# Attention and experts on eight cores: three bulk loads moved in the queues

## The edit

The load of the value embeddings leaves SyncE's queue, where it stood behind `q2rep[1]`, and goes to GpSimd's queue, where it waits for `q2rep[0]`. The up and gate loads no longer wait for the value embeddings, only for `k_spread` and `q2rep[1]`. The load of the down weights is issued right behind the first split, without a wait for `y2_back[0]`, and their split follows the second split, without a wait for `x1_done`.

```diff
             spread_q(1)
-            sp.dma_start(evw[:, :, :, :, :].rearrange("p b j r d -> p (b j r d)"), evrows).then_inc(ev_in, 16)
             load_xb(0)
...
+            pool.wait_ge(q2rep_in[0], 16)
+            pool.dma_start(evw[:, :, :, :, :].rearrange("p b j r d -> p (b j r d)"), evrows).then_inc(ev_in, 16)
             pool.wait_ge(k_spread_in, 4 * 16)
             pool.wait_ge(q2rep_in[1], 16)
-            pool.wait_ge(ev_in, 16)
             for w in range(2):
                 load_weights(w, Wup[:, w, :, :].rearrange("p e i -> p (e i)"))
...
             split_weights(0, wuph[:, 0, :, :].rearrange("p e i -> p (e i)"),
                           wupl[:, 0, :, :].rearrange("p e i -> p (e i)"))
+            load_weights(2, Wdn.rearrange("p e a c -> p (e a c)"))
             pool.wait_ge(router_in, 3 * 16)
...
             split_weights(1, wuph[:, 1, :, :].rearrange("p e i -> p (e i)"),
                           wupl[:, 1, :, :].rearrange("p e i -> p (e i)"))
 
-            pool.wait_ge(y2_back[0], 4 * 16)
-            load_weights(2, Wdn.rearrange("p e a c -> p (e a c)"))
-            pool.wait_ge(x1_done, 2)
             split_weights(2, wdnh[:, :, :, :].rearrange("p e a c -> p (e a c)"),
                           wdnl[:, :, :, :].rearrange("p e a c -> p (e a c)"))
```

## The computation

```python
# attention: x is (16, 256, 128), 16 heads of 8
q, k, v = split(x @ Wattn + battn)
rel = jnp.tril(idx[:, None] - idx[None, :])
att = q k^T / sqrt(8) + einsum('bhtd,tsd->bhts', q, embk[rel])
att = softmax(where(causal, att, -inf))
y = att @ v + einsum('bhts,tsd->bhtd', att, embv[rel])
x = layernorm(x + y @ Wproj + bproj)
# experts
expert(x, Wg, Wu, Wd) = silu(x @ Wg.T) * (x @ Wu.T) @ Wd.T
probs = sigmoid(x @ Wr.T + rb);  cw = the two largest of probs, 0 elsewhere
x = layernorm(x + expert_shared(x) + sum_e cw[e] * expert_e(x))
```

## Where the time went without the edit

| what | value |
| --- | --- |
| time, median of 3 runs | 121.96 us (121.62 to 123.3) |
| the profiled execution | 122.39 us |
| its span on the slowest core (core 5) | 120.8 us |
| spans of the eight cores | 115.2 to 120.8 us |
| mean granted clock of TensorE, by core (0 to 7) | 0.974 0.973 0.977 0.994 0.994 0.981 0.973 0.995 |
| TensorE busy | 100.1 us, 83% |
| VectorE / ScalarE / GpSimd busy | 70% / 56% / 41% |
| `evw` load, 1024 KB, SyncE's queue, issue to landing | 11.7 us |
| `q2rep[1]` spread, 1024 KB, SyncE's queue, issue to landing | 8.9 us |
| up and gate weights, 2 x 1152 KB, GpSimd's queue, median to landing | 10.4 us |
| down weights, 1152 KB, GpSimd's queue, to landing | 6.9 us |

### Profiler output for the unedited kernel

How to read it: one execution, slowest core, us unless ns; L and a number is a source line. 1 busy time by engine, 2 the same in 40 slices (tenths; PEclk the granted TensorE clock), 3 DMA queues, 4 the chain that set the end, 5 groups by cost and what they waited for, 6 DMA issues and landing times.

```text
span 120.8 us, 4253 instructions; the slowest of 8 cores (115.2 to 120.8 us)
## 1 busy us (share of the span) xinstructions
PE 100.1 (83%) x1378; PEld 80.9 (67%) x1378; DVE 84.3 (70%) x238; ACT 67.4 (56%) x236; POOL 50.0 (41%) x57
## 2 busy tenths in 40 slices
PE   5799688969689819999997999973995899999930
PEld 5576567959455517767764668963984799999810
DVE  5283989898759002578575645777888779999962
ACT  4112366979738006199877143882644685866740
POOL 7100000000033019999700089982543656674810
PEclk9999999999999985999999999999999999999997
DMA  2752662389934996175364133780000000000101
GB/s 65 159 37 42 165 155 62 92 193 233 356 78 137 289 341 203 44 190 59 25 201 189 14 137 87 194 68 0 8 0 3 8 0 0 0 5 3 49 3 43
DMA packets 17766, 11.90 MB, mean 98 GB/s; under 512 B 11216, under 2 KB 16720, under 8 KB 17104
## 3 DMA queue, kind: packets, MB, share of 16 engines
q1 hardware_dynamic: 17312, 8.08, 29.4%
q0 software_dynamic: 432, 3.54, 8.8%
HBM read 8.76 MB, written 2.85 MB: 96 GB/s over the span
## 4 chain that ended last, share of the span: by engine, by line
PE 59%; DVE 14%; issue 12%; DMA 7%; SPq 3%; ACT 2%; DVEq 1%; ACTq 0%
PE TB L735 7%; PE S L751 4%; PE S L712 4%; PE TB L771 3%; PE S L771 3%; PE S L701 3%; DMA wkv<-in_Wkv 3%; PE S L918 2%; PE S L714 2%; PE S L921 2%; PE S L920 2%; PE TB L894 2%; PE TB L896 2%; PE TB L895 2%; DMA y2d<-z 2%
## 5 line engine op out<-in xcount | busy, mean ns | idle before, releaser
L611 POOL TENSOR_TENSOR quads<-qbd,quads 128x256 f16<-128x256 f32 x36 | 23.9, 674 | 14.5 <-ACT quads L1049 14.3
L966 ACT ACTIVATE prob<-S,nmax 128x256 f32<-128x256 f32 (+15 forms) x64 | 23.5, 386 | 10.3 <-DVE nmax L1119 9.9
L1119 DVE TENSOR_REDUCE nmax<-S 128x2 f32<-128x512 f32 (+15 forms) x32 | 13.6, 434 | 11.8 <-PE S L717 11.8
L1049 ACT ACTIVATE quads<-qbd 128x256 f16<-128x256 f32 x36 | 14.9, 414 | 10.7 <-DVE qbd L1256 10.2
L735 PE MATMUL TB<-ident,prob 128*128 128x128 f32 x96 | 15.2, 281 | 1.4 <-ACT prob L966 1.2
L583 POOL DMA_DIRECT2D w<-in_Wup x2 | 1.2, 616 | 31.8 <-DMA evw<-in_evrows 31.8
L966 ACT ACTIVATION_READ_ACCUMULATOR prob<-S,nmax 128x1 f32 x64 | 13.8, 216 | 0.0
L918 PE MATMUL S<-wdnh,quads 128*128 128x128 f16 x64 | 11.6, 219 | 1.6 <-DVE qbd L1271 1.5
L894 PE MATMUL TB<-xTh,wuph 128*128 128x256 f16 x44 | 12.0, 273 | 0.0
L896 PE MATMUL TB<-xTh,wupl 128*128 128x256 f16 x44 | 12.0, 272 | 0.0
L895 PE MATMUL TB<-xTl,wuph 128*128 128x256 f16 x44 | 12.0, 272 | 0.0
(11 more groups left out here) (152 smaller groups left out, 272.8 us busy)
## 6 DMA issues: line engine op xcount, KB each, us to landing
w<-in_Wup POOLq DMA_DIRECT2D x2, 1152.0 KB, 10.4
w<-in_Wdn POOLq DMA_DIRECT2D x1, 1152.0 KB, 6.9
q2rep<-qd SPq DMA_DIRECT2D x1, 1024.0 KB, 8.9
evw<-in_evrows SPq DMA_DIRECT2D x1, 1024.0 KB, 11.7
y1d<-z SPq DMA_DIRECT2D x2, 512.0 KB, 6.4
y2d<-z SPq DMA_DIRECT2D x8, 128.0 KB, 2.2
q2rep<-qd SPq DMA_DIRECT2D x1, 512.0 KB, 5.3
quads<-q_by_channel SPq DMA_DIRECT2D x4, 64.0 KB, 2.9
```

The lines of the kernel that those rows point to most:

```text
L611: nc.gpsimd.tensor_tensor(hidl[n % KEPT][:, :], hid[n % HELD][:, :], hidh[n % KEPT][:, :], ALU.subtract).then_inc(lo_done, 1)
L966: last = nc.scalar.activation(prob[:, PB[g]:PB[g] + W2], bank(o, n)[:, 256 * a:256 * a + W2], ACT.Exp, bias=nmax[:, g:g + 1], accum_out=su ...
L1049: nc.scalar.activation(hidh[n % KEPT][:, :], hid[n % HELD][:, :], ACT.Copy).then_inc(hi_done, 1)
L1119: nc.vector.tensor_reduce(nmax[:, 2 * j:2 * j + 2], bank(o, n)[:, :].rearrange("p (a w) -> p a w", a=2)[:, :, 0:W2], AX.X, ALU.max, negate ...
```

## Forecast, written ahead of the run

TensorE was taken to bound the kernel from 36 to 78 us, but for one hole. Hole (3.18 us) and low clock (about 1.5) make 4.7; two thirds counted: 122.0 - 3.2 = 118.8 us, between 116.3 and 122.0.

## On the chip

New time over old: 1.0386, so slower.

The changed kernel takes 127.47 us (median of 4 runs, 126.11 to 130.4), the kernel before 122.63 us: a ratio of 1.0386 with a 95% interval of 1.0223 to 1.0549. It is slower, where 118.8 us was forecast. The profiled execution took 127.74 us; its slowest core, core 7, has a span of 126.2 us, the eight cores 117.9 to 126.2 us.

What follows compares the result with a forecast made beforehand.

Steps and rivals of the forecast that it cites:

- that takes a backlog off GpSimd, but buys little: Down-weight split on GpSimd, at 69.86 us before: done before the experts start, little gain as TensorE waits until 81.95 us anyway.
- The hole of 3.18 us in TensorE's value-embedding products, with 1.5 us of low clock behind it: First value-embedding products: an instruction fetch held up behind up and gate loads, then clock 0.71; together 4.7 us can go.
- two thirds of 4.7 us: Share of the slowest core's hole and low clock counted as gain, since other cores hold less: 3.2 us.
- The second query spread lands sooner, the up and gate loads start some 5 us earlier: Loads before the value-embedding products: start near 30 us for 35.24, land near 39 us, ahead of the hole.
- The rival, slower by the value embeddings beside the key spread, 124 us: Second sequence's spreads held up, fetch still stalled: some 2 us more, 124 us; chance of slower by over 2%: 0.08.
- A fetch that falls into the down-weight load "keeps part of" the hole: TensorE's instruction fetch beside the down-weight load near 46 us: part of the hole would stay, no size of its own.

## Looking back

### Why the prediction was wrong

**Main cause.** The change is slower because the down weights are loaded and split early; without that part it measured a ratio of 0.998 (0.994 to 1.003), and that part alone in the kernel before 1.037 (1.031 to 1.043). In the kernel before, nearly all of that is the split on GpSimd: the split moved early, with the load of the down weights left out, measured 1.036 (1.028 to 1.043), and the load moved early without the split 1.010 (1.006 to 1.013). While GpSimd computes the low halves (4.56 us), VectorE's addition of the sums that came back through DRAM does not get through: it takes up to 3.98 us in place of 0.36 (the longest with the down weights alone early) and ends 0.28 us after GpSimd's work. The first output projection waits for it, and all of TensorE's later work stands behind that projection. On the slowest core of the change TensorE waited 2.96 us, its granted clock over the 6.6 us behind the wait fell to 0.74 of the upper level (2.4 GHz) in the mean, and the stretch from the projection to the copy of the second sequence's value-embedding result took 10.90 us instead of 9.28. Inside the whole change the share of the split is less sure: with the split put back behind the first norm, and all loads left early, the ratio was 1.015 (1.005 to 1.025) in place of 1.039 (1.022 to 1.055), but the median of all six runs was 1.025 times that of before.

The Trainium skill says in "SBUF — State Buffer", sections "SBUF: two separate sides" and "Who interferes with whom", that a VectorE instruction with two inputs in SBUF and a GpSimd instruction that reads SBUF exclude each other, and that the one that comes second is blocked until the first is done. The traces agree: the addition has two inputs in SBUF and is held; the copy from PSUM (0.69 us) and the reciprocal with one input (0.34 us) beside the same GpSimd instruction are not. They go further than the page where the split was cut in nine: on seven of eight cores the addition was held until the last piece was done, 3.34 us on one of them, and not over one piece of 0.67.

**The step that failed: "that takes a backlog off GpSimd, but buys little".** The early load and split of the down weights were priced at nothing; alone in the kernel before they cost 3.7%, about 4.5 us. That GpSimd's work would fall beside VectorE's addition at the end of the first sequence wasn't looked at. In the kernel before, the split waits for the first norm, and the addition is over by then (63.62 us, with the split from 69.86 us, on the slowest core).

**The hole of 3.18 us in TensorE's value-embedding products, with 1.5 us of low clock behind it: about right as to the size, wrong as to what its end brings.** This was the term that should have given the gain. The hole did shrink: the stretch from the first value-embedding product to the copy of the last went from 8.57 to 7.79 us in the mean of the cores, and from 10.69 to 6.93 on the slowest (core 5 before, core 7 in the change). But the first product came 1.84 us later in the mean and 3.63 us later on the slowest core, which took it back. With the down weights left where they were, the change measured 0.998 of the time: two thirds of 4.7 us were forecast (that is 3.1; the sum has 3.2), and nothing came. One line was also misread: the prediction has the up and gate loads landed at 44.72 us, but only the first of the two had landed by then, and the second landed at 47.5 us.

**"The second query spread lands sooner, the up and gate loads start some 5 us earlier": false.** The loads start at 32.5 us in the mean of the cores instead of 33.5. The spread took 9.2 us in the median of the cores without the value embeddings behind it, and 8.6 with them, so it had not been slowed by them; and on two cores the spill of the keys took over 7 us beside the early value embeddings (3.1 to 4.1 before), so that the second query spread was issued 4.5 and 5.1 us later than it had been on the same core. On the slowest core it landed at 33.7 us, TensorE waited 2.0 us for it, and the clock was 0.63 from 32 to 38 us.

**The rival, slower by the value embeddings beside the key spread, 124 us: the delay was seen on those two cores, but it is not the cause of the loss.** The hole that goes pays for it: with the down weights left where they were, the ratio was 0.998.

**A fetch that falls into the down-weight load "keeps part of" the hole: right in kind.** A stall without a wait stood in the scores of the second sequence where the down load was early: 0.76 to 1.04 us on five of the eight cores of the change, 2.41 us on a core with the load alone early. The load alone costs 1.0% (0.6 to 1.3). That the stall is a fetch of instructions was not shown: the traces show time without a wait, beside bulk traffic, and in the kernel before with the early split and no such load there was none at that place.

What stays open is how the loss divides within the whole change. The split put back leaves 1.5% of 3.9, and the load left out leaves about 0.8% (123.69 and 123.81 us beside 122.73 us, no interval); so taking out either returns more than half, and the two shares cannot simply be added. On the slowest core, the only one of the change where the split waited for the load (1.56 us), the subtraction still had 2.1 us to go when VectorE reached the addition, which took 2.38 us; on the other seven the addition took 0.41 to 1.25 us. That the load costs more by delaying the split in this way fits that core, but is argued and not shown.

### What to carry to other kernels

Before moving GpSimd work into a stretch where GpSimd looks idle, list VectorE's instructions of that stretch that read two tensors from SBUF, and see which of them TensorE waits for: such an instruction can then take as long as GpSimd's work still lasts, and the profile shows it as busy time of VectorE, not as a wait (2.38 us here in place of 0.36). A wait that looks needless (here the one for the first norm) may be what keeps two engines apart. A hole that closes on the critical path brought no gain here, since a transfer that was moved was put beside another that the path needed.

### What the runs showed of the hardware

- GpSimd's subtraction in nine pieces, back to back, held VectorE's addition until the last piece was done on seven of eight cores (3.34 us on one, pieces of 0.67 us); on the eighth the addition took 0.46 us and ended 1.96 us before the last piece did. The pieces also took longer in sum: 5.69 us for 4.56, and the casts 3.15 us for 2.10.
- The spill of `y2d`, 128 KB a piece, takes 2.2 to 2.5 us, by core, in the kernel before and 4.8 to 7.1 us in the change, beside a load of 1152 KB on GpSimd's queue (medians of a core's four pieces for the first sequence).
- The spread of 1024 KB from DRAM over all partitions took 8.6 us in the median of the cores with another 1024 KB load right behind it on the same queue, and 9.2 us with that load ahead of it on GpSimd's queue.
- Behind the first output projection the same work takes 9.28 us or 10.5 to 11.7 us, by whether the clock fell after TensorE's wait for the addition (0.75 over 6 us on a core that had waited 3.70 us). It did not fall on every core that waited: after waits of 2.10, 2.11 and 2.98 us the stretch still took 9.28 us.
